# Layer 0: the value convolution moved into the sixth tile; layer 1: keys and values in two buffers, chunks run on over the frames' ends

## The chip, the core and the metric

One NeuronCore of a Trainium2 chip runs the whole program in one launch. The metric is the device time in microseconds; before the change it is the median of three runs, 5275.99 us.

## What is computed

The reference takes x, eight frames of 128 channels by 96 x 96 positions, through two attention layers in float32:

```python
# layer 0: each position attends, over all 8 frames, to 17 neighbours (3x3 at distances 1 and 3)
g  = neighborhoods(conv1x1(x, g_w, g_b));  th = neighborhoods(conv1x1(x, theta_w, theta_b))
ph = conv1x1(x, phi_w, phi_b)
y  = softmax(ph . th) . g
y_r = relu(a + b) / 17 . g_r            # a, g_r from an rgb image; b from x
x  = conv1x1(y, W) + conv1x1(y_r, rgb_W) + x
# layer 1: per frame, 9216 queries, 2304 pooled keys and values of 64 channels
g_x, phi_x = maxpool2(conv1x1(x, g)), maxpool2(conv1x1(x, phi))
y  = softmax(theta(x) . phi_x) . g_x
x  = batchnorm(conv1x1(y, W)) + x
```

## The kernel before, in words

The order of the work is written out by hand, engine by engine; semaphores join the engines, and every engine takes its instructions strictly in order. TensorE is PE, VectorE DVE, ScalarE ACT, GpSimd POOL; SyncE (SP) issues all loads and stores.

**Layer 0** (`layer0`, L165) walks 96 image rows, each in 6 tiles of 16 columns (`ct` 0 to 5; the tile's number over all rows is `n`). In the turn of tile n, PE does four things (L581 to L596): `scores` of tile n (L452), `value_tile` of tile n-3 (L560), `turn_tile` of tile n-2 (L542), and then the row's odd jobs, `job_y` (L494) and `job_x` (L516). A tile's path is: PE `scores`; DVE `mask_scores` (L748); ACT `exp` (L666); POOL `low_parts` (L833); PE `turn_tile`; ACT `take_t` (L671) and DVE `take_t` (L760) copy the turned probabilities; PE `value_tile`, which waits for both copies; DVE `divide` (L765). ACT's `take_t` of tile n-3 stands behind `exp` and `rgb_relu` of tile n-1 in its queue.

The odd jobs of row r prepare coming rows. In tile 0, `conv_g` (L415) computes g of row r+4: 8 matmuls into bank `mb_ps`. DVE `take_g` (L724) adds the bias, also in tile 0; POOL `rest_of_g`, ACT `cut_sum` and `cut_rest` and DVE `take_g_low` split it in three bf16 parts; SP stores and reloads them as windows. In tiles 1 and 2, `conv_th` makes the two halves of row r+4's keys (banks `mc_ps`, `mb_ps`), which DVE `take_th` (L712) copies in the same tiles. In tiles 3 and 4, `conv_ph` makes row r+1's queries in the same two banks, taken by DVE `take_q` and ACT `take_b` (L630). `turn_y` in tiles 0 and 3 and `conv_out` in tiles 1 and 4 finish the row before, whose output DVE `take_z` (L779) writes in tiles 1 and 4. At the head of row r SP waits until both halves of row r-2's output are written (`z_ready`, L374), then issues the load of x's row r+5, the store of row r-2 and five loads of rgb windows; the two loads of g's windows and the store of g follow on the same queue.

**Layer 1** (`layer1`, L862) walks 8 frames of 18 chunks of 512 queries (`chunk`, one function per engine, driven by `chunk_loop`, L1023); a chunk takes the 2304 keys in 18 steps, `kt`. In each step PE computes `scores` (L1143: a bf16 matmul with `k_lo`, then a float32 one with `k_hi`), ACT the exponential (L1305), POOL the low part of the probabilities (L1087), and PE, four steps later (LAG), `values` (L1149: 12 matmuls against `v_t`). Through the chunk, PE also makes the score maxima of the next chunk (`max_scores`, L1110, steps 0, 2, 5, 8 and 11, reduced by DVE at L1411 out of the four banks of `mx_ps`), the next chunk but one's queries (`conv_q`, step 12) and the row of maxima (`max_row`, step 15), which ACT `take_max` and DVE `low_max` bring into the queries (`q_mx`) for step 0 of the next chunk. Chunks 3 to 14 of a frame hold two convolutions each, at steps 14 and 16, for the next frame's keys and values (`conv_kv`, pooled by DVE at L1396); the code runs them in the last frame too, for a frame that doesn't exist.

The keys and values of a frame sit in `k_hi`, `k_lo` and `v_t`, one copy each. Next frame's keys are made ahead in `k_next` (ACT `next_keys`, chunks 15 and 16), its values scaled by ACT in chunk 17 and turned by PE in that chunk's steps 14 to 17 (`turn_v`: 18 transposes into three banks of `mx_ps`). DVE biases and bounds the values in chunks 15 and 16 (`bias_v`, `bound_v`, `factor_v`). When a frame's last chunk is over, every engine runs `end(b)`: PE does the last four `values`, `turn_y` and `conv_out`; ACT copies `k_next` into `k_hi` (`take_keys`), waits until the last `values` has read `v_t`, copies the turned values into it (`take_v`) and takes `v_unscale`; DVE makes `k_lo` (`low_keys`, one instruction over 2304 columns) and the low part of `v_t` (`low_v`). Only then does the next frame's first chunk start:

```python
def end(b):                                     # PE, L1252
    for kt in range(KT - LAG, KT):
        values(kt, g)
    turn_y(g, [(maxrow_low, g + 2)])
    conv_out(g)
def end(b):                                     # DVE, L1533
    dve.wait_ge(st_done, (b + 1) * (CHUNKS * KT))
    low_keys(b + 2)
    divide(...); low_v(b + 2); low_y(...); add_x(...)
```

Inside a frame there is no such end: a chunk's last four `values`, its `divide`, `turn_y` and `conv_out` run in steps 0 to 9 of the chunk behind it.

## Time and profile before

| | us |
|---|---|
| median of 3 runs (lowest, highest) | 5275.99 (5274.86, 5276.80) |
| the profiled execution, its own time | 5270.9 |
| its span, first to last instruction | 5269.1 |
| busy: PE, DVE, POOL, ACT | 4983.8 (95%), 4064.6 (77%), 3530.9 (67%), 3322.8 (63%) |
| mean granted PE clock | 0.984 of full |

Layer 0 takes the span's first 1960 us, layer 1 the rest from about 2034 us. Matmuls are pipelined and their ends are modelled, so PE's busy time says little by itself; the starts of a repeated instruction say more.

### The profile page before, as it was taken

What the parts mean: (1) busy time and instruction counts of PE and PEld (TensorE: products, weight loads), DVE (VectorE), ACT (ScalarE), POOL (GpSimd) and SP (SyncE); (2) the same over time, 40 slices, a digit from 0 to 9 for tenths busy, and PEclk for the clock granted to TensorE, in tenths of its full rate; (3) what the DMA queues carried; (4) which work ended last, traced back from release to release, by engine and by line L of the source; (5) the groups of instructions that cost most, each with busy time, mean ns of one, the idle gap of its engine ahead of it and who ended that gap; (6) DMA issues with size and microseconds to landing.
All of it is one profiled execution on the core that took longest, in us unless ns stands there. A gap on an engine that the chain in (4) does not pass through costs nothing.

```text
span 5269.1 us, 194227 instructions
## 1 busy us (share of the span) xinstructions
PE 4983.8 (95%) x81858; PEld 3350.9 (64%) x81858; DVE 4064.6 (77%) x8187; ACT 3322.8 (63%) x6660; POOL 3530.9 (67%) x3850
## 2 busy tenths in 40 slices
PE   4999999999999977999999999999999999999999
PEld 3777777777777754665665665665665665665665
DVE  2888888888888876777777777777777777777777
ACT  0666666676666654666666666666666666666666
POOL 0444444444444444888888888888888888888887
PEclk9999999999999998999999999999999999999999
DMA  6766666666666631001001001001001001000000
GB/s 128 139 132 133 132 129 130 127 133 132 128 133 132 133 67 70 14 14 50 14 14 48 14 14 50 14 14 50 14 14 48 14 14 50 14 14 14 12 14 16
DMA packets 620415, 331.94 MB, mean 63 GB/s; under 512 B 583995, under 2 KB 585449, under 8 KB 615273
## 3 DMA queue, kind: packets, MB, share of 16 engines
q1 hardware_dynamic: 619561, 319.60, 27.0%
q8 instruction: 652, 10.68, 0.9%
q14 instruction: 202, 1.65, 0.1%
HBM read 211.25 MB, written 108.28 MB: 61 GB/s over the span
## 4 chain that ended last, share of the span: by engine, by line
PE 52%; DVE 5%; issue 4%; ACT 1%; POOL 1%; DMA 0%; SPq 0%; POOLq 0%; DVEq 0%; ACTq 0%
PE o_ps L1158 17%; PE st_ps L1146 10%; PE st_ps L1144 10%; PE mx_ps L1117 7%; DVE part_max L1411 4%; PE mx_ps L1125 3%; PE m_ps L1105 2%; PE m_ps L1140 1%; PE m_ps L1172 1%; PE m_ps L1166 1%; PE m_ps L1173 1%; POOL probs_low L1087 1%; DVE v_f L1451 0%; DMA x_sb<-layer_out 0%; DVE q_mx L1422 0%
## 5 line engine op out<-in xcount | busy, mean ns | idle before, releaser
L1087 POOL TENSOR_TENSOR probs_low<-probs 128x512 f16<-128x512 f32 x2592 | 2667.5, 1052 | 642.3 <-ACT probs L1305 628.2
L1305 ACT ACTIVATE probs<-st_ps 128x512 f32<-128x512 f32 x2592 | 1500.3, 596 | 984.1 <-PE st_ps L1146 972.3
L1411 DVE TENSOR_REDUCE part_max<-mx_ps 128x2 f32<-128x1024 f32 (+1 forms) x1450 | 1553.7, 1114 | 295.6 <-PE mx_ps L1117 283.5
L1158 PEld LDWEIGHTS o_ps<-v_t,probs 128*128 128x128 bf16 x20736 | 1102.0, 98 | 676.6 <-issue 449.9
L1146 PE MATMUL st_ps<-q_hl,k_hi 128*128 128x512 f32 x2592 | 1498.8, 585 | 0.0
L1158 PE MATMUL o_ps<-v_t,probs 128*128 128x65 f16 (+1 forms) x20736 | 1376.1, 195 | 16.2 <-POOL probs_low L1087 16.1
L1158 PE MATMUL o_ps<-v_t,probs_low 128*128 128x65 f16 x10368 | 1045.8, 192 | 0.0
L1144 PE MATMUL st_ps<-q_mx,k_lo 128*128 128x512 bf16 x2592 | 991.5, 383 | 7.0 <-DVE q_mx L1422 5.1
L836 POOL TENSOR_TENSOR probs_low<-probs 128x336 f16<-128x336 f32 x576 | 431.2, 749 | 793.7 <-ACT probs L668 793.7
L1158 PEld LDWEIGHTS o_ps<-v_t,probs_low 128*128 128x128 f16 x10368 | 815.2, 99 | 0.0
L668 ACT ACTIVATE probs<-neg_s,lifted 128x336 f32<-128x336 f32 x576 | 332.4, 577 | 540.2 <-DVE lifted L757 529.6
L1117 PE MATMUL mx_ps<-k_hi,q_hl 64*128 64x512 f32 (+1 forms) x2720 | 508.0, 435 | 15.1 <-DVE part_max L1411 2.7
L1146 PEld LDWEIGHTS st_ps<-q_hl,k_hi 128*128 128x128 f32 x2592 | 499.2, 193 | 3.2
L460 PE MATMUL s_ps<-th,q_all 128*32 128x240 f32 (+1 forms) x9216 | 451.7, 314 | 1.3 <-ACT b_all L633 1.3
L460 PEld LDWEIGHTS s_ps<-th,q_all 128*32 128x32 f32 x9216 | 241.6, 109 | 309.9 <-issue 211.4
L1117 PEld LDWEIGHTS mx_ps<-k_hi,q_hl 64*128 64x128 f32 x2720 | 215.3, 186 | 297.4 <-issue 191.8
L476 PE MATMUL y_ps<-g_far,p_t 80*32 80x192 bf16 x6912 | 316.0, 248 | 61.5 <-ACT p_t L673 59.1
L1144 PEld LDWEIGHTS st_ps<-q_mx,k_lo 128*128 128x128 bf16 x2592 | 251.4, 97 | 163.5 <-ACT probs L1305 137.0
L673 ACT COPY p_t<-t_high_ps 96x512 bf16<-96x512 bf16 x576 | 330.3, 574 | 14.8 <-PE t_high_ps L549 9.8
L831 POOL TENSOR_TENSOR f_rgb<-f_relu,rgb_mask 110x128 f32<-110x128 f32 x576 | 333.8, 580 | 0.0
L754 DVE CUSTOM_DVE_ANT_0 neg_s<-s_ps,mask 128x336 f32<-128x336 f32 x576 | 290.8, 505 | 36.3 <-PE s_ps L460 26.7
L772 DVE TENSOR_TENSOR y_sb<-y_ps,factor 128x256 f32<-128x256 f32 x576 | 244.5, 424 | 87.4 <-PE y_ps L480 71.2
(164 smaller groups left out, 7950.2 us busy)
## 6 DMA issues: line engine op xcount, KB each, us to landing
g_far<-layer_g SPq DMA_DIRECT2D x96, 720.0 KB, 6.0
g_near<-layer_g SPq DMA_DIRECT2D x96, 432.0 KB, 4.8
x_rows<-in_x_dram SPq DMA_DIRECT2D x96, 384.0 KB, 5.8
layer_out<-z_row SPq DMA_DIRECT2D x96, 384.0 KB, 6.7
x_sb<-layer_out SPq DMA_DIRECT2D x32, 1152.0 KB, 9.2
out_dram<-res SPq DMA_DIRECT2D x144, 256.0 KB, 2.0
layer_g<-g_parts SPq DMA_DIRECT2D x96, 288.0 KB, 3.1
gr_win<-rgb_fields_padded SPq DMA_DIRECT2D x480, 33.5 KB
```

What stands on the lines that cost most here:

```text
L460: mm = pe.matmul(s_ps[j * STRIP:(j + 1) * STRIP, ct % 2, at:end], q_all[:, r % R2, c0:c0 + STRIP_COLS, :].rearrange("p c f -> p (c f)"), t ...
L668: act.activation(probs[:, ct % RP, :], neg_s[:, ct % 2, :], ACT.Exp, bias=lifted[:, ct % 2:ct % 2 + 1], scale=-1.0, accum_out=sums[:, ct:c ...
L673: act.copy(p_t[:, n % 2, :, :], th_ps[0:KB, 0:BLOCKS * P].rearrange("p (k q) -> p k q", q=P)).then_inc(t_act, 1)
L831: pool.tensor_tensor(f_rgb[:, ct, :], f_relu[:, ct % 2, :], rgb_mask[:, :], ALU.mult).then_inc(f_ready, 1)
L836: pool.tensor_tensor(probs_low[:, ct % RP, :], probs[:, ct % RP, :], high(probs[:, ct % RP, :]), ALU.subtract).then_inc(low_ready, 1)
L1087: pool.tensor_tensor(probs_low[:, kt % RING_P, :], probs[:, kt % RING_P, :], prob_high(kt), ALU.subtract).then_inc(low_done, 1)
L1117: mm = pe.matmul(mx_ps[:, use % MX + n, 0:width], q_hl[half, u, q:q + P], keys[half, key:key + width], start=True, stop=True)
L1144: pe.matmul(st_ps[:, kt % 2, :], k_lo[:, kt * P:(kt + 1) * P], q_mx[:, u, :], start=True, stop=False)
L1146: pe.matmul(st_ps[:, kt % 2, :], k_hi[:, kt * P:(kt + 1) * P], q_hl[:, u, :], start=False, stop=True).then_inc(st_done, 1)
L1158: mm = pe.matmul(out, part[:, q * P:(q + 1) * P], v, start=(kt == 0 and q == 0 and n == 0), stop=(kt == KT - 1 and n == 2), skip_group_che ...
L1305: act.activation(probs[:, kt % RING_P, :], st_ps[:, kt % 2, :], ACT.Exp).then_inc(exp_done, 1)
L1411: dve.tensor_reduce(part_max[:, :].rearrange("p (half q s) -> p half q s", half=2, s=SUBS)[:, :, tile, sub], mx_ps[:, use % MX:use % MX + ...
```

## The change

In layer 0, `conv_g` with its waits becomes `start_g(r)`; it is issued at the end of tile 5 of the row before (for the first row, ahead of the loop), no longer in tile 0. DVE takes both halves of the keys a tile later (tiles 2 and 3) and the second half of the output row in tile 5 instead of 4. In layer 1, `k_hi`, `k_lo`, `v_t` and `v_unscale` get a second side and `k_next` goes; `start`/`end` around each frame go, so that a frame's last chunk drains in the next frame's first one like any other. The work of `end` moves into the last chunks: `low_keys` in four pieces (chunk 16 behind `factor_v`, chunk 17 at steps 10, 12, 14), `turn_v` at steps 14 and 15, `take_unscale` and two thirds of `take_v` at step 16, the last third and `low_v` at step 17. `max_scores` of the new frame's first chunk waits for `v_ready`, as before. What the last frame did for a frame behind it is dropped.

```diff
+            def start_g(r):
+                pe.wait_ge(b_ready, r * 2 + 2)
+                pe.wait_ge(q_ready, r * 2 + 2)
+                pe.wait_ge(x_loaded[(r + LEAD) % XR], times(r + LEAD, XR))
+                conv_g(r + LEAD)
...
             conv_ph(1, 0, mb_ps)
+            start_g(0)
...
-                if more and ct == 0:
-                    pe.wait_ge(b_ready, r * 2 + 2)
-                    pe.wait_ge(q_ready, r * 2 + 2)
-                    pe.wait_ge(x_loaded[(r + LEAD) % XR], times(r + LEAD, XR))
-                    conv_g(r + LEAD)
...
+                if r + 1 + LEAD < HEIGHT and ct == 5:
+                    start_g(r + 1)
...
-                    if ct in (1, 4) and r > 0:
-                        take_z(ct // 4, r - 1)
-                    if ct in (1, 2) and more:
-                        take_th(ct - 1, r + LEAD, (mc_ps, mb_ps)[ct - 1])
+                    if ct in (1, 5) and r > 0:
+                        take_z(ct // 5, r - 1)
+                    if ct in (2, 3) and more:
+                        take_th(ct - 2, r + LEAD, (mc_ps, mb_ps)[ct - 2])
...
-    V_SLOTS = (14, 15, 16, 17)
+    V_SLOTS = (14, 15)
...
-        k_next = sb("k_next", [P, KEYS], F32R)
-        k_hi = sb("k_hi", [P, KEYS], F32R)
-        k_lo = sb("k_lo", [P, KEYS], BF16)
-        v_t = sb("v_t", [P, KT, VW], F16)
+        k_hi = sb("k_hi", [P, 2, KEYS], F32R)
+        k_lo = sb("k_lo", [P, 2, KEYS], BF16)
+        v_t = sb("v_t", [P, 2, KT, VW], F16)
...
             for b in range(frames):
                 for i in range(CHUNKS):
-                    chunk(b, b * CHUNKS + i, i, i % UNROLL, i == 0, i if i >= CHUNKS - UNROLL else False)
-                chunk.end(b)
+                    chunk(b, i, b * CHUNKS + i, i % UNROLL, b + 1 < frames)
...
+                    if g < LAST:
+                        if kt == 0:
+                            pe.wait_ge(q_low, g + 2)
+                            if i == 0:
+                                pe.wait_ge(v_ready, b + 1)
+                            if new_frame:
+                                pe.wait_ge(khi_ready, (b + 2) * 4)
+                        for pair in pairs_of(kt):
+                            max_scores((u + 1) % UNROLL, pair, uses + used, (side + 1) % 2 if new_frame else side)
+                            used += 2
+                    if more and not at_edge(i) and kt in KV_SLOTS:
...
                     if kt < LAG:
-                        if not first:
+                        if g > 0:
                             values(KT - LAG + kt, g - 1)
...
-            def end(b):
...
...
+                    if more and i == CHUNKS - 1 and kt == 16:
+                        take_unscale(b + 1)
+                        take_v(range(2), b + 1)
+                    if more and i == CHUNKS - 1 and kt == 17:
+                        take_v(range(2, 3), b + 1)
...
-            def take_keys(count):
-                act.wait_ge(knext_ready, count * 4)
-                act.copy(k_hi[:, :], k_next[:, :].bitcast(F32)).then_inc(khi_ready, 1)
...
-            dve.memset(v_t[:, :, :], 1.0).then_inc(zeroed, 1)
-            dve.memset(k_lo[CI:P, :], 0.0).then_inc(zeroed, 1)
+            dve.memset(v_t[:, :, :, :], 1.0).then_inc(zeroed, 1)
+            dve.memset(k_lo[CI:P, :, :], 0.0).then_inc(zeroed, 1)
...
-                    if i_st == CHUNKS - 2 and kt == 17:
+                    if more and i == CHUNKS - 2 and kt == 17:
                         factor_v(b + 2)
...
+                        low_keys(0, b + 1)
+                    if more and i == CHUNKS - 1 and kt in (10, 12, 14):
+                        low_keys(kt // 2 - 4, b + 1)
+                    if more and i == CHUNKS - 1 and kt == 17:
+                        low_v(b + 1)
```

## Rows read from the trace of the kernel before

**Rows 1.** PE's timeline, layer 0, one row: start, us, instruction [idle before <-releaser].

```profile
523.05 0.78 PE L460 MATMUL s_ps<-th,q_all 128*32 128x240 f32 x16
524.41 0.27 PE L476 MATMUL y_ps<-g_far,p_t 80*32 80x192 bf16 x4 [0.58 <-ACT p_t L673]
...
526.01 1.49 PE L418 MATMUL mb_ps<-w_g,x_rows 128*96 128x64 f32 x16
527.44 0.78 PE L460 MATMUL s_ps<-th,q_all 128*32 128x240 f32 x16
528.03 0.27 PE L476 MATMUL y_ps<-g_far,p_t 80*32 80x192 bf16 x4
...
539.64 0.78 PE L460 MATMUL s_ps<-th,q_all 128*32 128x240 f32 x16
541.60 0.78 PE L460 MATMUL s_ps<-th,q_all 128*32 128x240 f32 x16
```

**Rows 2.** DVE's and ACT's timelines in the same row of layer 0.

```profile
524.01 0.51 DVE L754 CUSTOM_DVE_ANT_0 neg_s<-s_ps,mask 128x336 f32<-128x336 f32 x1
...
525.66 0.58 ACT L673 COPY p_t<-t_high_ps 96x512 bf16<-96x512 bf16 x1
...
540.07 1.17 ACT L633 ACTIVATE b_all<-mb_ps,cols 64x384 f32<-64x384 f32 x2
```

**Rows 3.** PE's timeline, layer 1: the bf16 score matmul that opens a step.

```profile
2406.82 0.38 PE L1144 MATMUL st_ps<-q_mx,k_lo 128*128 128x512 bf16 x1
...
2428.45 0.38 PE L1144 MATMUL st_ps<-q_mx,k_lo 128*128 128x512 bf16 x1
...
2459.20 0.38 PE L1144 MATMUL st_ps<-q_mx,k_lo 128*128 128x512 bf16 x1
...
2480.62 0.38 PE L1144 MATMUL st_ps<-q_mx,k_lo 128*128 128x512 bf16 x1
...
2501.19 0.38 PE L1144 MATMUL st_ps<-q_mx,k_lo 128*128 128x512 bf16 x1
...
2568.28 0.38 PE L1144 MATMUL st_ps<-q_mx,k_lo 128*128 128x512 bf16 x1
...
2590.37 0.38 PE L1144 MATMUL st_ps<-q_mx,k_lo 128*128 128x512 bf16 x1
```

**Rows 4.** Timelines of ACT, POOL and DVE at the end of layer 1's first frame.

```profile
2427.33 0.68 ACT L1283 ACTIVATE q_mx<-m_ps,lift 1x512 bf16<-1x512 f32 x1 [0.77 <-PE m_ps L1140]
2428.04 0.60 ACT L1305 ACTIVATE probs<-st_ps 128x512 f32<-128x512 f32 x1
...
2428.71 4.35 POOL L1087 TENSOR_TENSOR probs_low<-probs 128x512 f16<-128x512 f32 x2 [0.74 <-ACT probs L1305]
...
2429.10 3.07 DVE L1470 SCALAR_TENSOR_TENSOR k_lo<-kv_raw,cols,k_next 64x2304 bf16<-64x2304 f32 x1 [0.37 <-PE st_ps L1146]
...
2433.70 1.25 ACT L1340 CAST v_t<-mx_ps 128x512 f16<-128x512 f32 x3 [2.01 <-PE o_ps L1158]
```

**Rows 5.** DMA issues of the page: KB each, median us to landing.

```profile
x_rows<-in_x_dram SPq DMA_DIRECT2D x96, 384.0 KB, 5.8
```

**Rows 6.** DVE's and POOL's timelines: one small DVE operation twice, and POOL beside it.

```profile
2008.88 0.15 DVE L1461 TENSOR_TENSOR v_max<-v_max 64x1 f32<-64x1 f32 x1
...
2406.74 5.04 POOL L1087 TENSOR_TENSOR probs_low<-probs 128x512 f16<-128x512 f32 x5 [0.29 <-ACT probs L1305]
...
2406.78 1.01 DVE L1461 TENSOR_TENSOR v_max<-v_max 64x1 f32<-64x1 f32 x1
```

**Rows 7.** DVE's and PE's timelines ahead of layer 1's first frame.

```profile
1971.73 1.98 DVE L1379 MEMSET k_lo<- 1x2304 bf16 x1 [0.54 <-issue]
...
1986.05 18.04 PE L1125 MATMUL mx_ps<-x_sb,w_kv 128*128 128x384 f32 x48 [11.26 <-DMA x_sb<-layer_out]
```

**Rows 8.** PE's timeline, then a window (us, busy by engine, PEclk, DMA, GB/s), layer 0.

```profile
791.69 0.27 PE L487 MATMUL ma_ps<-ident,y_sb 128*128 128x128 f32 x1 [1.73 <-issue]
...
792.66:796.07 3.41, 3.41 (x61) 2.89 (x63) 1.39 (x5) 0.00 (x0) 1.04 (x1) 0.50 0.05 11
```

More of the change, by code:

```diff
@@ L956, in layer1 @@
         x_loaded = sem("x_loaded")
-        knext_ready = sem("knext_ready")
         khi_ready = sem("khi_ready")
@@ L1082, in _, with chunk @@
                 pool.sem_inc(stored[u], 16)
-            def chunk(b, g, i, u, first, last):
+            def chunk(b, i, g, u, more):
                 for kt in range(KT):
@@ L1088, in chunk @@
                                        ALU.subtract).then_inc(low_done, 1)
-            chunk.start, chunk.end = lambda: None, lambda b: None
-            chunk_loop(pool, chunk)
+            chunk_loop(chunk)
         @block.tensor
@@ L1108, in conv_q, with max_scores @@
                 mm.then_inc(q_done, 1)
-            def max_scores(u, pair, use, keys):
+            def max_scores(u, pair, use, side):
                 pe.wait_ge(mx_reduced, use + (2 - MX))
@@ L1117, in max_scores @@
                     mm = pe.matmul(mx_ps[:, use % MX + n, 0:width], q_hl[half, u, q:q + P],
-                                   keys[half, key:key + width], start=True, stop=True)
+                                   k_hi[half, side, key:key + width], start=True, stop=True)
                 mm.then_inc(mx_done, 2)
@@ L1173, in conv_out, with chunk @@
                 pe.matmul(m_ps[:, :], w_out_lo[:, :], y_hl[:, :], start=False, stop=True).then_inc(z_done, 1)
-            def chunk(b, g, i, u, first, last):
-                i_st = None if isinstance(last, bool) else i
+            def chunk(b, i, g, u, more):
+                side = b % 2
                 uses = uses_before(b, i)
                 used = 0
+                new_frame = i == CHUNKS - 1
                 for kt in range(KT):
@@ L1188, in chunk @@
-                    if kt == 0:
-                        pe.wait_ge(q_low, g + 2)
-                        if first:
-                            pe.wait_ge(v_ready, b + 1)
-                        if i_st == CHUNKS - 1:
-                            pe.wait_ge(knext_ready, (b + 2) * 4)
-                    for pair in pairs_of(kt):
-                        max_scores((u + 1) % UNROLL, pair, uses + used, k_next if i_st == CHUNKS - 1 else k_hi)
-                        used += 2
-                    if not at_edge(i) and kt in KV_SLOTS:
-                        if u == 0:
+                    scores(u, kt, side)
@@ L1250, in start @@
                 max_row(0)
-            def end(b):
-                g = (b + 1) * CHUNKS - 1
-                for kt in range(KT - LAG, KT):
-                    values(kt, g)
-                turn_y(g, [(maxrow_low, g + 2)])
-                conv_out(g)
-            chunk.start, chunk.end = start, end
-            chunk_loop(pe, chunk)
+            start()
+            chunk_loop(chunk)
+            for kt in range(KT - LAG, KT):
+                values(kt, LAST)
+            turn_y(LAST)
+            conv_out(LAST)
         @block.scalar
@@ L1289, in take_y @@
                     half = slice(odd * CI, (odd + 1) * CI)
-                    y = act.activation(y_tiles(half)[:, :, odd, :], turned(half), ACT.Copy, scale=v_unscale[half, :])
+                    y = act.activation(y_tiles(half)[:, :, odd, :], turned(half), ACT.Copy,
+                                       scale=v_unscale[half, g // CHUNKS % 2:g // CHUNKS % 2 + 1])
                 y.then_inc(yt_copied, 1)
@@ L1444, in low_y @@
                     half, other = slice(odd * CI, (odd + 1) * CI), slice((1 - odd) * CI, (2 - odd) * CI)
-                    low = dve.scalar_tensor_tensor(y_tiles(other)[:, :, odd, :], turned(half), v_unscale[half, :],
+                    low = dve.scalar_tensor_tensor(y_tiles(other)[:, :, odd, :], turned(half),
+                                                   v_unscale[half, g // CHUNKS % 2:g // CHUNKS % 2 + 1],
                                                    y_tiles(half)[:, :, odd, :].bitcast(F32), ALU.mult, ALU.subtract)
@@ new lines, in chunk @@
+                    if more and i == CHUNKS - 1 and kt == 17:
+                        low_v(b + 1)
+            for n in range(NCONV):
+                pool_kv(n * (CONV // 4), n)
+            dve.wait_ge(mx_reduced, NCONV)
+            bias_v(NCONV)
+            for n in range(2):
+                bound_v(n, 1)
+            factor_v(1)
+            for n in range(4):
+                low_keys(n, 0)
+            low_q(0, 0)
+            low_v(0)
+            low_q(1, 1)
+            for pair in range(PAIRS):
+                reduce_max(pair, NCONV + 2 * pair)
```

232 lines of the change are left out of this document (102 added, 130 removed).

## Prediction

> **What bounds the kernel now.** The profile's table is read first: TensorE (PE) is busy nearly throughout, in both layers, so the time is PE's instructions plus the places where PE stands still. Those are found from the starts of an instruction that repeats, since the ends of matmuls are modelled. In layer 0, PE's timeline of one row shows the six score groups that open the tiles: the row takes 541.60 - 523.05 = 18.55 us, the same to 0.01 us in most of the rows 1 to 91 [rows 1]. The reader is to see one wait in it: in tile 0 the values start 1.36 us after the scores (524.41 against 523.05), in tile 1 only 0.59 us after (528.03 against 527.44), and the wait is for ACT's copy of the turned probabilities. So each row loses 1.36 - 0.59 = 0.77 us. The cause is the tile before: tile 5 has no odd job and lasts 541.60 - 539.64 = 1.96 us, too short for the path that leads from its scores to ACT's copy. In tile 0, where DVE was free, that path took 0.96 us to the mask (524.01) and 3.19 us to the end of ACT's copy (525.66 + 0.58) [rows 2]; PE comes back for it after 1.96 + 0.59 = 2.55 us.
>
> In layer 1 the bf16 score matmuls give each chunk's start. A chunk without convolutions takes 2480.62 - 2459.20 = 21.42 us, one with two of them 2590.37 - 2568.28 = 22.09 us. The last chunk of a frame and the first of the next take together 2459.20 - 2406.82 = 52.38 us [rows 3], against 42.84 for two ordinary ones: 9.5 us lost at each of seven joins (the six others are alike). The timelines at the join show why: DVE makes the low keys in one piece of 3.07 us; POOL's two operations beside it take 4.35 us; ACT stands idle 2.01 us until the last values are through, and only then copies the new ones [rows 4].
>
> **The change, part by part.** *Layer 0.* PE's g convolution lasts from 526.01 to 527.44, 1.43 us [rows 1]. Without it and without the wait, tile 0 lasts 4.39 - 1.43 - 0.77 = 2.19 us; tile 5 becomes 1.96 + 1.43 = 3.39 us. PE then returns for tile 5's path after 3.39 + 0.59 = 3.98 us: no wait is left there. Late next is tile 0's own path: PE returns after 2.19 + 0.59 = 2.78 us, the copy needs 3.19 + 0.05 us. So 0.46 us of waiting moves to tile 1, and a row gains 0.77 - 0.46 = 0.31 us, 91 rows 28 us. Bounds: nothing, if the wait moves whole, and 0.77 us a row, 70 us, if it goes. The waits that move with the convolution: for ACT's copies of b, which today end at 541.24 (540.07 + 1.17), 0.36 us ahead of the end of tile 5 [rows 2], where the new wait stands; PE's scores of the next row would queue behind it. And for the row of x: SP loads it at the head of the row before, behind the output's second half, which DVE now writes a tile later; it lands in 5.8 us [rows 5], is wanted some 16 us into the row, and SP's store and window loads shift with it by the same tile. The convolution issues no DMA, and SP's later waits stay behind g's third part, which comes no later. Both costs nothing. DVE's key copies come a tile later, but PE needs them only for the odd job at the end of that tile, over 1 us behind DVE's start on it; without that cover a row would pay about 0.5 us, the mask's length. The bank that g leaves is freed by DVE's first odd job of the next row, two tiles ahead of its next use.
>
> *Layer 1, the joins.* The four drained value steps, the copy of the keys, the wait for the values' copy and the output of the last chunk all move under the next chunk's steps, as between other chunks. Three costs stay. (a) 18 turns of the values: today step 17 starts 21.63 us into the last chunk, against 20.57 us in an ordinary one [rows 3], so 13 turns and what else differs cost 1.06 us; 18 cost 1.5 us. (b) The first piece of the low keys stands on DVE ahead of the reductions that free PE's banks. Its share of 3.07 us is 0.77 us. But the trace has a second price: a DVE operation that takes 0.15 us with POOL idle took 1.01 us when POOL had started one 0.04 us earlier; it ended 0.04 us behind POOL's (five in 5.04 us) [rows 6]. The piece comes about 0.3 us into POOL's next operation but one of those, with some 0.6 us of it to run: 1.4 us in all (bounds 0.8 and 1.8). The Trainium skill, "SBUF — State Buffer", section "Who interferes with whom", says that a DVE instruction with two SBUF inputs contends with a GpSimd one that reads SBUF and that the one that issued first blocks the other fully. It speaks against cutting the low keys into four and putting them beside POOL's steady stream; by durations alone the join would cost 0.6 us less, 4 us in all. By rows 6 I take the lock. The three later pieces (steps 10, 12, 14) hold up the reductions and the queries' low parts, but PE's next use of these is at step 15, which now comes later by the turns; POOL, delayed in turn, feeds values that PE reads four steps later. I take 0, bound 3 x 1.0 us. (c) The maxima of the new frame's first chunk still wait for the new values. ACT's exponential of step 16 ends at 2428.64, 0.2 us after step 17 began [rows 3, 4]; with the five turns gone from step 16, 0.6 us after. Then come two one-column copies (0.3 by the like operation of rows 6), two thirds of 1.25 us, an exponential of 0.60, the last third, 0.42, and DVE's low part of it, about as long: 3.1 us after step 17's start. PE is there after one step, 0.84 us, and the scores, 0.4 us: it waits 1.9 us. Sum: 1.5 + 1.4 + 1.9 = 4.8 us for 9.5, so 4.7 us gained, 33 us at seven joins (bounds 0 and 50).
>
> *Layer 1, the last frame* loses its 12 chunks' convolutions, 12 x (22.09 - 21.42) = 8 us, and its last chunk the maxima, turns and key copies. POOL's last operation ends today 26.2 us into such a chunk (2428.71 + 4.35 - 2406.82); then POOL sets the pace, 18 x 1.01 + about 1.7 us for the first scores and exponential, 19.9 us: 6 us gained. Together 14 us (bounds 12 and 16). The tail of outputs stays.
>
> *The start.* Four memsets double, by about 2 us each, ahead of PE's first convolution; PE waits 11.26 us there for x [rows 7]: nothing, at most 8 us without that cover.
>
> Sum: 28 + 33 + 14 = 75 us. The profiled execution took 5270.9 us (span 5269.1 and 1.8 around it) and would take 5196; the runs' median is 5.1 us above it, so the forecast is 5276 - 75 = **5201 us**.
>
> **Rivals.** (A) Layer 0's wait goes whole, because tile 0's path is shorter once DVE no longer waits for g there: 91 x 0.46 = 42 us more, 5159. For it: DVE's stall for g is on that tile; against: in rows 2 the mask came before it. (B) The wait moves in full to tiles 1 and 3, where DVE now has two copies more ahead of its mask: 5229. (C) The join keeps more of its price: the low keys' pieces and POOL's stream block each other until PE waits at step 15, 7 x 3 = 21 us; or the 1.9 us wait costs clock too. In layer 0 a wait of 1.73 us was followed by 3.41 us at 0.50 granted, 1.2 GHz [rows 8], which costs up to 1.7 us, 12 us at seven joins: 5213 to 5234. (D) It doesn't do what it says: the wait for the new values, still a single set of banks, becomes the join, and nothing of the 33 us comes: 5234. (E) Slower: PE stops in tile 5 for ACT's copies of b, and everything behind it too. It bites from 0.36 us of lateness and decides from 0.36 + 75/91 = 1.2 us; at 1.5 us, a row pays 1.1 us and the time is 5201 + 104 = 5305. Against it: the copies' own tile is unchanged, and the convolution behind which they wait today ends as early in its tile as before.
>
> **How the numbers follow.** The forecast's case has 0.50, A 0.16, B 0.10, C 0.14, D 0.05, E 0.03, no change 0.02. The range runs from A, less a few us for the joins' upper bound, to D: 5153 to 5235. 0.2% is 10.5 us, about what a measurement of this kernel can tell from no change: faster 0.95, same 0.02, slower 0.03.
>
> **What would show it.** Layer 0's rows at about 18.2 us, no wait of the values in tile 0 and one near 0.5 us in tile 1; joins of 47 to 48 us for two chunks, with one PE wait for the last of the new values near 2 us; the last frame's chunks all at 21.4 us. Wrong: rows still at 18.5 us, a wait in tile 5 for b, POOL as the releaser of PE's values, or joins over 50 us.

## The result, and the profile after

The changed kernel takes 5183.48 us in the median (5181.14 to 5190.59, 4 runs), against 5276.4 (4 runs) for the kernel before on the same chip: 0.9825 of it, 95% interval 0.9808 to 0.9842. The profiled execution has a span of 5180.5 us, 88.6 less than before; the medians lie 92.9 us apart because the profiled execution before was 5.5 us under its median and this one 1.3 under. The forecast was 5201 us with a range of 5153 to 5235.

By stage, from the starts of repeating matmuls in both traces (us). A join is the last chunk of a frame together with the first of the next:

```
stage                                            before    after   change  forecast
layer 0, first score group to that of last tile  1816.3   1772.0    -44.3   -28
g's convolution, now once ahead of the loop                          +1.4     -
last tile of layer 0 to layer 1's first score      88.0     91.2     +3.2     0
seven joins (last chunk + next frame's first)     367.1    333.3    -33.9   -33
last frame: 16 chunks, then the last chunk and the outputs          -16.0   -14
other chunks of the frames, 0.01 to 0.03 more in every other frame   +1.0     0
```

**Layer 0.** PE's timeline of one ordinary row, at the score groups and the values that follow them (start, us, instruction):

```profile
518.89 0.78 PE L468 MATMUL s_ps<-th,q_all 128*32 128x240 f32 x16
519.49 0.27 PE L484 MATMUL y_ps<-g_far,p_t 80*32 80x192 bf16 x4
...
521.19 0.78 PE L468 MATMUL s_ps<-th,q_all 128*32 128x240 f32 x16
522.07 0.27 PE L484 MATMUL y_ps<-g_far,p_t 80*32 80x192 bf16 x4
...
524.78 0.78 PE L468 MATMUL s_ps<-th,q_all 128*32 128x240 f32 x16
...
533.68 0.78 PE L468 MATMUL s_ps<-th,q_all 128*32 128x240 f32 x16
...
535.55 1.52 PE L418 MATMUL mb_ps<-w_g,x_rows 128*96 128x64 f32 x16
537.00 0.78 PE L468 MATMUL s_ps<-th,q_all 128*32 128x240 f32 x16
```

Tile 0 now goes on with its values after 0.60 us: its wait [rows 1] is gone. In tile 1 the values followed the scores after 0.59 us there; now it is 522.07 - 521.19 = 0.88: 0.29 us of waiting have moved to it. The row lasts 537.00 - 518.89 = 18.11 us instead of 18.55. DVE's mask and ACT's copy in tile 0 of the same row show the path:

```profile
519.85 0.51 DVE L759 CUSTOM_DVE_ANT_0 neg_s<-s_ps,mask 128x336 f32<-128x336 f32 x1 [0.53 <-PE s_ps L468]
```

```profile
521.46 0.56 ACT L678 COPY p_t<-t_high_ps 96x512 bf16<-96x512 bf16 x1
```

The mask starts 0.96 us after the scores, as in [rows 2]; the copy ends at 522.02, 3.13 us after them, against 3.19 in [rows 2].

**The joins.** The bf16 scores that open a chunk or a step, in PE's timeline of layer 1 after: first the last chunk of the first frame with its steps 1, 2 and 3, then step 17, then the first two steps of the next frame and its second chunk.

```profile
2367.25 0.38 PE L1144 MATMUL st_ps<-q_mx,k_lo 128*128 128x512 bf16 x1
2368.83 0.38 PE L1144 MATMUL st_ps<-q_mx,k_lo 128*128 128x512 bf16 x1
2369.66 0.38 PE L1144 MATMUL st_ps<-q_mx,k_lo 128*128 128x512 bf16 x1
2372.94 0.38 PE L1144 MATMUL st_ps<-q_mx,k_lo 128*128 128x512 bf16 x1
...
2390.15 0.38 PE L1144 MATMUL st_ps<-q_mx,k_lo 128*128 128x512 bf16 x1
2390.98 0.38 PE L1144 MATMUL st_ps<-q_mx,k_lo 128*128 128x512 bf16 x1
2394.37 0.38 PE L1144 MATMUL st_ps<-q_mx,k_lo 128*128 128x512 bf16 x1
...
2414.18 0.38 PE L1144 MATMUL st_ps<-q_mx,k_lo 128*128 128x512 bf16 x1
```

The two chunks take 2414.18 - 2367.25 = 46.93 us, against 52.38 in [rows 3]. Two steps are long: step 2 of the last chunk, 2372.94 - 2369.66 = 3.28 us (1.96 in an ordinary chunk), and step 0 of the new frame, 2394.37 - 2390.98 = 3.39 (1.58). DVE's, POOL's, ACT's and PE's timelines show what stands there; the fourth quarter of the low keys, later in the same chunk, is there for comparison.

```profile
2367.21 1.00 DVE L1452 TENSOR_TENSOR v_max<-v_max 64x1 f32<-64x1 f32 x1
...
2368.51 1.30 DVE L1462 SCALAR_TENSOR_TENSOR k_lo<-kv_raw,cols,k_hi 64x576 bf16<-64x576 f32 x1
2369.73 4.60 DVE L1401 TENSOR_REDUCE part_max<-mx_ps 128x2 f32<-128x1024 f32 x4
...
2388.49 0.81 DVE L1462 SCALAR_TENSOR_TENSOR k_lo<-kv_raw,cols,k_hi 64x576 bf16<-64x576 f32 x1
...
2391.73 1.49 DVE L1470 TENSOR_TENSOR v_t<-mx_ps,v_t 128x512 f16<-128x512 f32 x3 [0.82 <-ACT v_t L1340]
```

```profile
2367.16 5.55 POOL L1088 TENSOR_TENSOR probs_low<-probs 128x512 f16<-128x512 f32 x5 [0.28 <-ACT probs L1304]
```

```profile
2391.10 1.08 ACT L1340 CAST v_t<-mx_ps 128x512 f16<-128x512 f32 x2
...
2392.55 0.29 ACT L1340 CAST v_t<-mx_ps 128x128 f16<-128x128 f32 x1
```

```profile
2393.32 0.74 PE L1117 MATMUL mx_ps<-k_hi,q_hl 64*128 64x512 f32 x4 [1.73 <-issue]
```

The first quarter of the low keys takes 1.30 us. It started 0.35 us after one of POOL's operations, which ended 0.69 us into it; POOL's next operation then took 1.55 us instead of 1.04. The fourth quarter started 0.10 us before an operation of POOL's ended and took 0.81 us, no more than such a quarter takes with POOL idle (0.79 to 0.81, ahead of layer 1's first frame); here it was POOL's next operation that took longer, 1.63 us. So the two engines did these operations one after the other, and the one that came second waited. PE's maxima of the new frame start at 2393.32, 0.1 us after DVE's last low part (2391.73 + 1.49): that is the wait for which the profile names no releaser ("issue").

Three of the seven joins take 46.9 us, four 48.0 to 48.2. In those four the granted clock fell behind this wait; windows of the join after the third frame, ahead of the fall and in it, and of the first join (us, busy of PE, PEld, DVE, ACT, POOL, then the granted clock):

```profile
3189.00:3190.80 1.80, 0.82 (x9) 0.49 (x10) 1.10 (x4) 1.00 (x3) 1.39 (x2) 1.00 0.00 0
3190.90:3194.30 3.40, 3.40 (x30) 2.03 (x26) 2.03 (x2) 1.19 (x2) 1.60 (x2) 0.50 0.02 5
2391.00:2394.40 3.40, 1.67 (x24) 0.91 (x21) 1.96 (x4) 2.33 (x6) 2.58 (x3) 1.00 0.00 0
```

0.50 is the lower of the clock's two levels, 1.2 GHz. The first chunk takes 24.3 to 24.5 us with it and 23.2 without: some 1.25 us a time, the mechanism of [rows 8] and the second half of the forecast's rival C. The Trainium skill, "TensorE: Matmul & The Clock Gate", Part 1, has the clock fall when the array has been idle; here equal waits of 1.7 to 1.8 us brought it in four joins of seven.

The joins of the kernel before had this loss too, which the forecast did not count. In each of the seven the clock stood at 0.50 for 6.8 us, as here at the first (columns as above):

```profile
2434.47:2441.29 6.82, 4.76 (x14) 2.02 (x14) 4.26 (x8) 3.13 (x8) 0.66 (x1) 0.50 0.05 19
```

At the full clock PE's 4.76 us would have been half as long, so at most 2.4 us of each old join was clock: an estimate, as some of it lay under other waits.

**The last frame.** Its second chunk takes 4830.78 - 4809.40 = 21.38 us, without convolutions. The last chunk's first steps follow at 0.83 us, and POOL works through it without a pause:

```profile
4809.40 0.38 PE L1144 MATMUL st_ps<-q_mx,k_lo 128*128 128x512 bf16 x1
...
4830.78 0.38 PE L1144 MATMUL st_ps<-q_mx,k_lo 128*128 128x512 bf16 x1
...
5150.51 0.38 PE L1144 MATMUL st_ps<-q_mx,k_lo 128*128 128x512 bf16 x1
5151.35 0.38 PE L1144 MATMUL st_ps<-q_mx,k_lo 128*128 128x512 bf16 x1
5152.18 0.38 PE L1144 MATMUL st_ps<-q_mx,k_lo 128*128 128x512 bf16 x1
```

```profile
5149.63 21.02 POOL L1088 TENSOR_TENSOR probs_low<-probs 128x512 f16<-128x512 f32 x21
```

POOL's last operation ends 5149.63 + 21.02 - 5150.51 = 20.1 us into the last chunk. The forecast had 19.9, for 26.2 before.

### The profile page after: what moved, and what is told of

It is laid out like the page before. It is cut to its first block, busy times and chain, and to the rows that moved or that the text cites. A ratio compares the mean times of both kernels' runs of the same rounds, so it can differ in the third digit from the quotient of the medians.

```text
span 5180.5 us, 193792 instructions
## 1 busy us (share of the span) xinstructions
PE 4948.6 (96%) x81760; PEld 3327.5 (64%) x81760; DVE 4029.3 (78%) x8157; ACT 3275.3 (63%) x6635; POOL 3518.1 (68%) x3850
## 4 chain that ended last, share of the span: by engine, by line
PE 53%; DVE 5%; issue 4%; POOL 0%; ACT 0%; DMA 0%; SPq 0%; DVEq 0%; POOLq 0%; ACTq 0%
PE o_ps L1159 18%; PE st_ps L1146 10%; PE st_ps L1144 10%; PE mx_ps L1117 7%; DVE part_max L1401 4%; PE mx_ps L1125 2%; PE m_ps L1105 2%; PE m_ps L1140 1%; PE m_ps L1173 1%; PE m_ps L1167 1%; PE m_ps L1174 1%; POOL probs_low L1088 0%; DVE v_f L1442 0%; DMA x_sb<-layer_out 0%; PE mx_ps L1131 0%
## 5 line engine op out<-in xcount | busy, mean ns | idle before, releaser
L1117 PE MATMUL mx_ps<-k_hi,q_hl 64*128 64x512 f32 (+1 forms) x2880 | 537.2, 435 | 42.2 <-DVE part_max L1401 16.1
L1117 PEld LDWEIGHTS mx_ps<-k_hi,q_hl 64*128 64x128 f32 x2880 | 227.7, 186 | 341.0 <-issue 212.5
L678 ACT COPY p_t<-t_high_ps 96x512 bf16<-96x512 bf16 x576 | 328.2, 570 | 20.1 <-PE t_high_ps L554 15.2
L484 PE MATMUL y_ps<-g_far,p_t_low 80*32 80x128 bf16 x6912 | 298.6, 219 | 3.3 <-issue 3.3
```

Of the source, the lines that this page charges most:

```text
L484: pe.matmul(y_ps[j * STRIP:(j + 1) * STRIP, 0:parts * CI], p[0:keys, ct % 2, k, j * STRIP:(j + 1) * STRIP], g, start=(k == 0 and p is p_t) ...
L1117: mm = pe.matmul(mx_ps[:, use % MX + n, 0:width], q_hl[half, u, q:q + P], k_hi[half, side, key:key + width], start=True, stop=True)
```

## Experiments

Layer 0 is read below by three numbers: the median length of each tile, the sum of rows 1 to 90, and what this sum has over 90 times the tiles' medians (the excess). Two thirds of the excess or more stand in the tiles that hold the 19 to 39 stalls of over 0.6 us. In most of these stalls PE waits for nothing that the profile shows. Some bring the lower clock behind them: in rows 1 to 90 it stood at 0.50 for 6.8 us in after, 17 in the split and 27 in the kernel with the narrow output convolution, both further down.

**Each half alone.** The file of one kernel up to layer 1, then that of the other.

```
layer0_alone: layer 0 of after, layer 1 of before
layer1_alone: layer 0 of before, layer 1 of after
```

> Only layer 0's part of the change; layer 1 is that of the kernel before (frames joined by draining, memsets not doubled). In the profile of after, layer 0 from its first to its last tile is 44 us shorter, the convolution ahead of the loop takes 1.4 of it back, and the way from the last tile to layer 1's first score is 3 us longer. Theory: the two halves add, and the 3 us are the clock in layer 0's drain, so they come with this half: rows of 18.11 us, the way from the last tile to the first score 91 us, and 5276 - 43 + 3 = 5236 us. Rival 1: the 3 us are the doubled memsets, so they stay away here: 88 us for that way and 5233 us. Rival 2: part of layer 0's gain comes from something in the other half (a colder clock, another layout): rows above 18.2 us and 5248 us, the forecast's 28 us.

> Only layer 1's part of the change; layer 0 is that of the kernel before. Theory: joins of 46.9 or 48.1 us as in after, seven of them 34 us, the last frame 16 us, together 50 us less: 5226 us, and the way from layer 0's last tile to the first score 88 us. Rival 1 (doubled memsets cost the 3 us at layer 1's start): 91 us for that way, 5229 us. Rival 2 (the joins' gain is in part a clock effect of the shorter layer 0): joins of 49 us and more, 5240 us.

Layer 0 alone: 5236.12 us, 0.9935 (0.9916 to 0.9954) of before; its rows have 18.12 us, its first to last tile 1772.1 us, as in after. Layer 1 alone: 5223.63 us, 0.9906 (0.9887 to 0.9925); the joins sum to 335.9 us, first score to last chunk 3158.1, against 3156.3 in after. The halves add, stage by stage, and none of layer 0's gain comes from the other half. (By the medians they give 36 and 48 us of 5271.85, together 84, and the whole change gave 93 on its own chip; the intervals cover the difference.) The way between the layers is 91.3 us in the first and 90.5 in the second, so neither theory of its 3 us stands: both put it in one half alone. These windows from layer 0's last tile to layer 1's first score tell more (columns as above). They are of before, after, layer 1 alone and the kernel with the earlier values further down:

```profile
1946.03:2034.00 87.97, 39.30 (x313) 22.30 (x313) 53.88 (x89) 20.59 (x33) 2.11 (x4) 0.68 0.32 120
```

```profile
1903.04:1994.20 91.16, 42.63 (x313) 23.85 (x313) 60.87 (x92) 18.60 (x33) 2.12 (x4) 0.64 0.31 115
```

```profile
1947.92:2038.45 90.53, 42.09 (x312) 23.84 (x313) 60.71 (x91) 18.12 (x31) 1.16 (x2) 0.63 0.31 116
```

```profile
1910.09:1997.87 87.78, 39.47 (x313) 22.45 (x313) 60.85 (x92) 18.59 (x32) 2.10 (x4) 0.68 0.32 120
```

The doubled memsets show as 7 us more on DVE in all but the first; the last has them and takes no longer than before. What goes with the length is the mean granted clock, 0.68 or 0.63 to 0.64, and PE's busy time, 39 or 42 us for the same matmuls. The memsets cost nothing, as forecast; the 3 us are the clock in the drain, which fell early or late in different executions of the same code. Why, is open.

**DVE's copies back in their old tiles.**

```
-  if ct in (1, 5) and r > 0: take_z(ct // 5, r - 1)
-  if ct in (2, 3) and more:  take_th(ct - 2, ...)
+  if ct in (1, 4) and r > 0: take_z(ct // 4, r - 1)
+  if ct in (1, 2) and more:  take_th(ct - 1, ...)
```

> After, with DVE's copies of the output's second half and of the two halves of the keys back in the tiles where they were before (tiles 4, 1 and 2); g's convolution stays in tile 5. Theory (the forecast took this part of the change as costing and bringing nothing): rows of 18.11 us, 5183 us. Rival: this part is why layer 0 gained 43 us and not the 28 forecast; without it the masks of tiles 1 and 2 come late, the wait in tile 1 is 0.46 us or more: rows of 18.28 us, 5198 us.

5182.79 us, 0.9833 (0.9814 to 0.9852), the time of after. The tiles' medians are the same to 0.01 us, tile 1's wait with them. The rival falls: this part of the change neither costs nor brings anything that these runs can tell.

**g's convolution split.**

```
 def start_g(r): ...
-    conv_g(r + LEAD)
+    conv_g(r + LEAD, range(0, 5))
 def job_x(r, ct): ...
+    if more and ct == 0:
+        conv_g(r + LEAD, range(5, F))
```

> After, with g's convolution cut: five frames in tile 5, three in tile 0. Theory: what is left of the wait in layer 0 is the path from a tile's scores to ACT's copy, about 3.2 us, against the time until PE comes back for it; tile 0 lasts 2.29 us in after and tile 5 3.32. With 0.85 us of the convolution in tile 5 and 0.51 in tile 0, tile 5 lasts 2.81 and tile 0 2.80, PE is back after 3.39 us in both, and tile 1's 0.29 us go: rows of 17.82 us, 26 us less than after, 5157 us. Rival: DVE waits for g in tile 0 again, as before the change, its later operations come late, and the wait moves to tile 1 or 2: rows of 18.1 us, 5183 us.

5181.61 us, 0.9827 (0.9808 to 0.9846): no gain. Yet the step of the theory holds: the tiles' medians are 2.77, 3.30, 2.66, 2.94, 3.30 and 2.81 us, the wait in tile 1 is gone, the median row is 17.83 us. The rival falls too, as no tile's median took the wait. But most of the 29 us (0.32 in 90 rows) came back: the excess is 68.6 us, against 41.9 in layer 0 alone on the same chip, and rows 1 to 90 sum to 1669.6 against 1671.5. (In the next batch the split's rows were 4 to 10 us below those of after's layer 0, still far from 29.) Of the 27 us more, 17 are in the tiles that hold stalls, and 4 in others at the lower clock. Another 5 were hidden before: there the tile behind a stall was shorter than its median, as the stall covered the wait in tile 1.

One of the stalls, in PE's timeline of the split kernel; then the DMA engines in 1.3 us from its start, as busy tenths in 40 slices, and what the instruction queue brought (packets, MB, share):

```profile
1164.14 0.28 PE L489 MATMUL y_ps<-gr_win,f_rgb 110*32 110x64 f32 x4
1166.76 0.31 PE L489 MATMUL y_ps<-gr_win,f_rgb 110*32 110x64 f32 x4 [2.33 <-issue]
```

```profile
DMA  9210000000000000000000000013454435626666
...
q8 instruction: 1, 0.02, 5.9%
```

PE stops between two matmuls of one group of eight, with nothing to wait for. Queue q8 brings instructions, and it is PE's: in rows 10 to 79 of after, PE and its weight loads have 29261 and 29260 instructions and 2100 waits, and the queue brought 238 blocks:

```profile
317.59:1613.51 1295.92, 1266.96 (x29261) 942.39 (x29260) 1123.82 (x3501) 905.88 (x2240) 614.89 (x911) 1.00 0.64 135
```

```profile
q8 instruction: 238, 3.90, 1.4%
```

That is 16.4 KB and some 255 instructions a block; from one stall to another the split's trace has 256 for each block between them. In the split kernel the block of this stall lands at 1165.43, PE starts again 1.33 us later; all 33 of its stalls of over 0.6 us end 1.28 to 1.66 us behind such a landing. The Trainium skill, "Runtime: NRT & Kernel Launch", section "Instruction fetch mechanics", has instructions come in blocks of 16 KiB, 256 instructions, and calls the cost of crossing into the next one mostly hidden. The blocks agree with this trace. As to the cost, no long stall stands at 271 of the 304 blocks of rows 1 to 90, and at the other 33 it is 43 us in all.

**Are the blocks late behind the row's data?** Two kernels on top of the split: one stores an eighth of layer 0's output, the other moves the head of the row's transfers a tile ahead.

```
split_store_less, rows 0 to 93, and layer 1 reads x:
-  sp.dma_start(x1_dram[:, :, ...], z_row[:, r % R2, :, :])
+  sp.dma_start(x1_dram[0:1, :, ...], z_row[:, r % R2, 0:1, :])
split_dve: the split, with DVE's copies in their old tiles
```

> The split of g's convolution (five frames in tile 5, three in tile 0), with the store of layer 0's output cut to one frame of eight in the rows 0 to 93, and layer 1 reading the input x in place of layer 0's output: it leaves out seven eighths of that store, 0.34 of the some 0.95 MB that are moved at the head of a row. Theory: the 25 us that the split gained in its median row and lost again are stalls of PE without a releaser, which lie where a block of instructions comes late behind the row's transfers: with fewer of these, the excess of rows 1 to 90 over their median falls from 65 us to 40 or less, layer 0 by 25 us or more. Rival: PE outruns its instructions in the stretches of many small matmuls, whatever else is moved: excess 65 us, layer 0 as in the split.

> The split of g's convolution together with DVE's copies in their old tiles (so the output's second half is ready a tile earlier, and the store and the load of x that SP holds behind it start a tile earlier too). Theory: the stalls without a releaser hang on where the row's transfers stand against PE's stretches; the old tiles had an excess of 29 us where after has 41, so the split would have about 45 to 50 here: rows 1 to 90 sum to 1652 us, 17 less than the split. Rival: whatever the median row gains comes back as stalls, since the supply of instructions sets the pace of layer 0: sum 1665 to 1670 us.

5179.1 and 5190.15 us, one run each. Rows 1 to 90 sum to 1670.5 and 1671.8 us, the excess is 69.6 and 70.8, as in the split. Neither edit brought what its theory wanted: with 116 GB/s moved instead of 135, or with the transfers earlier, the stalls stay.

That does not clear the row's data, as neither edit thinned the transfers at the stalls. Of the 29 stalls with the smaller store, 24 begin in tile 0 and 5 in tile 4. The store lies in tile 1: there the packets' time fell from 0.81 to 0.49 of the 16 engines' time, but in tiles 5, 0 and 3 it stayed at 1.09, 0.43 and 1.02 (in the split 1.09, 0.44 and 1.03; packets overlap, so it can pass 1). The other kernel moves the full stretch and does not shorten it.

The traces speak for the theory. The stall shown above began as a full stretch of the row's transfers ended; windows of the microsecond before and of the stall (columns as above, the last but one is the DMA engines' share):

```profile
1163.20:1164.20 1.00, 1.00 (x50) 0.91 (x45) 1.00 (x2) 0.24 (x1) 0.59 (x2) 1.00 0.94 142
1164.40:1165.40 1.00, 0.03 (x2) 0.00 (x0) 0.30 (x4) 0.72 (x3) 0.00 (x0) 1.00 0.15 37
```

The transfer of its block starts at 1164.21, where this stretch ends. All 33 stalls of the split stand at blocks whose transfer began behind a microsecond in which the packets' time was over 0.8 of the engines'; 166 of the other 271 blocks began so too. In the twelve changed kernels of the table below, 1235 blocks of rows 1 to 90 began behind less than 0.4, and none of them brought a stall. So that a block comes late behind the row's data is likely. It is not shown: no kernel here thins the transfers of tiles 5, 0 and 3, and PE's stretches of small matmuls could lie in the same places.

**Same instructions with less work, and fewer instructions.**

```
split_out_narrow, and layer 1 reads x:
-  pe.matmul(ma_ps[:, 0:3 * P], w_out[:, :], y_t[:, :], ...)
+  pe.matmul(ma_ps[:, 0:64], w_out[:, :], y_t[:, 0:64], ...)
split_fewer:
-  for p, parts in ((p_t, GP), (p_t_low, GP - 1)):
+  for p, parts in ((p_t, GP), (p_t_low, GP - 1))[:2 if k < 3 else 1]:
```

> The split of g's convolution, with layer 0's output convolution cut from 384 to 64 columns and layer 1 reading the input x in place of layer 0's output: it leaves out five sixths of that convolution, but issues the same instructions. Twice a row 0.51 us become about 0.1. Theory: layer 0 goes at the pace at which PE's instructions arrive, so a row with the same instructions takes as long as before: the median row falls by about 0.8 us to 17.0, the stalls without a releaser grow by as much, rows 1 to 90 sum to 1670 us or a few us less, as in after, in the split and in two more layouts of it. Rival: the equal sums are chance, and the stalls hang on where a block's end falls: rows 1 to 90 sum to 1600 us, 70 less.

> The split of g's convolution, without the products of the near taps with the low parts of the probabilities (four weight loads and four matmuls in each tile): it leaves those products out. In the trace four such matmuls take 0.055 us of PE, so a row loses 0.33 us of PE's time and 48 of 866 of its instructions. The block of 256 instructions, 16 KB, that PE's own queue brings, lands 1.2 us or more before its first instruction starts, in every case, and all long stalls without a releaser end 1.2 to 1.4 us behind such a landing. Theory: these stalls are late blocks, so fewer instructions for nearly the same work means fewer stalls: rows 1 to 90 fall by clearly more than the 30 us of PE's time, from 1670 to 1630 or less, with an excess over the median row of 50 us or less against 68. Rival: the stalls come of something else and PE's time alone counts, in full or in half as with the narrower output convolution: 1640 to 1655 us, excess near 68.

5138.26 and 5142.52 us, one run each. The numbers of layer 0 (us; stalls of over 0.6 us, how many and their sum). The digit is the batch: kernels of one batch ran on the same chip, and the same layer 0 differs by up to 14 us between batches, so they are compared within one. Each line is of one profiled execution.

```
kernel                       tiles' medians  rows 1-90  excess  stalls
before                           18.55         1712.4     42.6   19, 21.1
after                            18.11         1670.7     41.3   23, 28.4
1 layer0_alone                   18.11         1671.5     41.9   24, 30.3
1 dve_old                        18.11         1665.0     35.4   20, 22.6
1 g_split                        17.79         1669.6     68.6   33, 43.2
2 keys_moved (layer 0 of after)  18.11         1680.6     51.0   28, 35.7
2 v_early (layer 0 of after)     18.11         1675.7     46.2   31, 36.5
2 split_store_less               17.79         1670.5     69.6   29, 41.2
2 split_dve                      17.79         1671.8     70.8   29, 40.4
3 join_spread (layer 0 of after) 18.11         1681.3     51.7   28, 35.7
3 split_out_narrow               17.21         1632.9     84.1   39, 53.2
4 join_gap (layer 0 of after)    18.11         1684.6     54.9   34, 39.1
4 split_fewer                    17.56         1631.0     50.7   23, 30.4
```

With the same instructions and 0.90 us less in a row's tiles than after (81 us in 90 rows), the narrow kernel is 48 us below its neighbour in the batch: the theory of a fixed pace fails, and so does its rival, since 32 us came back, 23 of them in the tiles that hold stalls and 4 in others at the lower clock.

The last kernel has 48 of 866 instructions less in a row, 288 blocks instead of 305 in rows 1 to 90, and 0.55 us less in its tiles (49 us). It is 54 us below its neighbour, and its excess is 4 us lower, where the split's is 18 to 33 us higher than its neighbours'. The bounds that its theory named, 1630 and 50 us, are missed by 1 us each.

So in these kernels the stalls grow when PE runs through the same instructions in less time, and do not when instructions go with the time: whoever shortens a row gets a part back as late blocks. What sets the moment at which a block is asked for was not found.

**The joins, one cost at a time.**

```
keys_moved:
   factor_v(b + 2)
-  low_keys(0, b + 1)          (chunk 16, step 17)
+  low_keys(0, b + 1)          (chunk 16, step 10)
v_early:
-  V_SLOTS = (14, 15)          take_v at steps 16, 16, 17; low_v at 17
+  V_SLOTS = (13, 14)          take_v at steps 14, 15, 15; low_v at 16
```

> After, with one line moved: the first quarter of the low keys is made at step 10 of the last chunk but one, not at its end, ahead of the reductions that open the last chunk. Theory (the forecast's 1.4 us for this piece: its own length and the time that POOL holds it up): step 2 of the last chunk, 3.28 us in after, falls to 1.96 as in other chunks, the last chunk from 23.73 to 22.4, and the joins sum to 333.3 - 9.2 = 324 us; the last chunk but one stays at 21.48. Rival 1: by the piece's length alone, as without the hold-up, 0.8 us: 22.9 and 328 us. Rival 2: the 1.3 us is the new frame's first maxima and not the piece: 23.7 and 333 us.

> After, with the values of the new frame turned one step earlier (steps 13 and 14 of the last chunk), ACT's copies of them right behind (one at step 14, two at step 15, ahead of the copy of the maxima), and DVE's low part of them at step 16. Theory (the forecast's 1.9 us at the new frame's first step): PE's wait for the new values goes, step 0 of the first chunk falls from 3.39 to about 1.6 us, and with no wait the clock no longer falls in its wake: first chunks of 21.4 us, all seven, against 23.18 to 24.46; the last chunk no longer than 24.2. Joins sum to 333.3 - 7 x 1.8 - 4 x 1.25 + 7 x 0.3 = 318 us. Rival: the wait goes over to the maxima's row, since ACT's copies now stand ahead of it: the join keeps its 47 to 48 us and the sum stays within 5 us of 333.

5179.32 and 5180.58 us, one run each; the verdict is in their joins. With the first quarter moved, step 2 takes 2.06 us, the last chunk 22.53, chunk 16 21.51, the joins sum to 322.2 us: the theory. (Of the 11.1 us, 8.5 are the seven shorter chunks; two clock falls remain instead of four.) The trace agrees with the rule that the forecast cited, of the Trainium skill's "SBUF — State Buffer", section "Who interferes with whom": of the 1.3 us, 0.49 is the hold-up behind POOL, 1.30 against 0.81 us for the same operation. At its new place the quarter takes 1.54 us, and yet chunk 16 grows by 0.03 us only.

The earlier values gave 329.0 us, not 318. The wait at the first step fell from 1.8 to 0.94 us, and no clock fall is left; but step 13 took 2.03 us instead of 0.83. PE's timeline there, then DVE's:

```profile
2388.41 0.58 PE L1146 MATMUL st_ps<-q_hl,k_hi 128*128 128x512 f32 x1
2389.33 0.34 PE L1131 MATMUL mx_ps<-ident,v_f 64*128 64x64 f32 x2 [0.33 <-DVE part_max L1401]
```

```profile
2386.00 1.54 DVE L1462 SCALAR_TENSOR_TENSOR k_lo<-kv_raw,cols,k_hi 64x576 bf16<-64x576 f32 x1
2387.47 1.81 DVE L1401 TENSOR_REDUCE part_max<-mx_ps 128x2 f32<-128x1024 f32 x2
```

The quarter of step 10 stands ahead of the last reductions, and the turns wait for these. The nine turns themselves are the larger part of the 2.03 us (1.63 in the next kernel, without that wait). At the frame's end DVE took the low part of the maxima's row first and the low values behind it; and step 17 grew from 0.83 to 1.28 us, with ACT's copies ahead of its exponentials.

**The values and the keys together.**

```
join_spread: as v_early, with take_unscale at step 7, take_v at 14, 14, 15,
   low_v at 15, and low_keys at steps 10 and 12 of chunks 15 and 16
join_gap: the same, with low_keys at (15, 10), (15, 12), (16, 10), (17, 6)
```

> After, with three edits at the join: all four quarters of the low keys leave the last chunk (two at steps 10 and 12 of the chunk two before it, two at the same steps of the chunk before it); the new values are turned at steps 13 and 14, copied by ACT two at step 14 and one at step 15, the factor's copies moved to step 7; DVE makes their low part at step 15, ahead of the low part of the maxima's row. In the run with the earlier turns alone step 13 took 2.03 us instead of 0.83, as the maxima's reductions stood behind two quarters of the low keys, and the low values stood behind the maxima's row on DVE, so PE still waited 0.9 us. Theory: both causes are gone here; the last chunk takes 22.5 us (21.4 and the 18 turns), the first 21.4 to 21.6, no clock fall at the joins: seven joins of 44.0 us, 308 us, 25 us less than after: 5158 us. Rival: the low values ahead of the maxima's row hold up the next chunk's first scores: step 0 or 17 grows by 0.6 to 1.3 us, joins of 45 us and more, 5166 us.

> The spread join, with the last two quarters of the low keys moved: the third stays at step 10 of the last chunk but one, the fourth goes to step 6 of the last chunk, where DVE waits 1.24 us for ACT in every chunk. In the spread join two quarters in the last chunk but one made it 22.15 us instead of 21.48, as the copies of the queries' low parts came late. Theory: it goes back to 21.5 us, the last chunk stays at 22.5 or takes 0.2 us more, and layer 1 is 3 to 5 us shorter than in the spread join; against the kernel before the time is 0.978 or 0.977 of it. Rival: the fourth quarter, held up by POOL, makes DVE's low part of the output late, PE waits for it at step 9: the last chunk 23.2 us or more, no gain.

The spread join takes 5170.58 us, 0.9787 (0.9765 to 0.9809). All seven joins have 43.9 to 44.0 us, no clock fall, sum 307.6: the theory. But two quarters in chunk 16 made it 22.15 us. With the fourth in DVE's gap at step 6 of the last chunk, chunk 16 takes 21.5 us again and the last chunk stays at 22.5: 5167.09 us (5159.87 to 5177.09, 5 runs), 0.9768 (0.9751 to 0.9785), the fastest kernel here that leaves nothing out. By their times the two can't be told apart; layer 1 takes 3135.7 us in the first and 3131.1 in the second, one trace each. Its first new frame, in PE's timeline:

```profile
2382.26 0.38 PE L1145 MATMUL st_ps<-q_mx,k_lo 128*128 128x512 bf16 x1
...
2404.80 0.39 PE L1145 MATMUL st_ps<-q_mx,k_lo 128*128 128x512 bf16 x1
2404.84 0.58 PE L1147 MATMUL st_ps<-q_hl,k_hi 128*128 128x512 f32 x1
2405.35 0.74 PE L1118 MATMUL mx_ps<-k_hi,q_hl 64*128 64x512 f32 x4
...
2426.20 0.38 PE L1145 MATMUL st_ps<-q_mx,k_lo 128*128 128x512 bf16 x1
```

The maxima follow the scores at once, without the 1.73 us of after, and the two chunks take 2426.20 - 2382.26 = 43.94 us. Layer 1, from its first score to its last chunk, takes 25.2 us less than in after. The time is only some 16 us below that of after because these runs were on another chip, where the same layer 0 took 14 us more for its rows and the kernel before 5289.25 us in the median; the ratios carry the comparison.

## Why the prediction was right or wrong

- **The wait in tile 0 goes, a smaller one comes in tile 1:** right, and late next was tile 0's own path, as said. **The term of 28 us was mis-sized; layer 0 gave 43.** Three sizes were off. Tile 5 became 3.32 us, not 3.39, as the convolution adds 1.36 us to a tile and not the 1.43 between its first matmul and the next scores. Tile 0 became 2.30 us, not 2.19, and its path 3.18 instead of 3.24: the wait is 0.29 us, not 0.46. Net 0.44 us a row instead of 0.31, 12 us in 91 rows; the rest is rows at the ends and a slightly smaller excess. Rival A, the wait gone whole, did not come: the mask started as late after the scores as before, and the path is shorter only by these 0.06 us. The split, which takes the rest of the wait away, shows what that is worth: most of its 29 us come back, as late blocks of instructions above all.
- **The tile-late keys and the convolution's waits at no cost:** right; undoing the first changed nothing, and no wait for b shows in tile 5, so rival E did not come.
- **The joins, 33 us:** 33.9, and that is luck, as errors cancel. The turns cost 1.02 us (steps 14 and 15), not 1.5; the low keys 1.32 as against 1.4; the last wait 1.80 as against 1.9. The clock, put with rival C, took back 1.25 us in four joins, 5 us in all; that the old joins had lost time to it too, the forecast did not see. That the wait was the new values' is shown by the kernels that moved them; that the three later quarters cost nothing is true only while nothing depends on the reductions they stand ahead of: with the turns one step earlier they cost 0.4 us.
- **The last frame, 14 us:** 16. The last chunk gave 5.8 for 6, with POOL as its pace, and the twelve convolutions 8.2 for 8; the two chunks before the last, 0.6 and 1.3, were not counted.
- **The start, nothing:** the memsets are hidden as said. The 3 us there are the clock.

## What to carry to other kernels

Where a wait is balanced away between two steps, look at the engine's other limit before counting the gain: the median step can shrink while the sum stays. An engine's own stream of instructions is such a limit where many small matmuls follow one another; compare the sum of rows with the median row, and look at when the instruction queue's blocks land and at what the DMA engines move ahead of them. At a join, list what each engine has queued ahead of the one operation that the next stage waits for, and move those pieces into gaps that every ordinary step has.

## What was not expected of the hardware

- PE's long stalls in layer 0, 21 to 53 us in the kernels of the table, end 1.2 to 1.7 us after a block of its instructions, 16.4 KB, has landed: every one of after and of the split does. In the twelve changed kernels none stands at a block that began behind DMA engines less than 40% busy.
- A DVE operation of 0.8 us took 1.30 where it came behind one of POOL's; where it came first, POOL's next took 1.63 us instead of 1.04.
- Equal waits of about 1.75 us of PE brought the half clock in four joins of seven, with layer 1 alone in six and with the keys moved in two, and waits of 0.94 us in none of seven.
- The same drain between the layers took 87.6 us with the keys moved, at a mean granted clock of 0.68, and 91.2 in after, at 0.64.
